# The head of a fused Mamba and mixture-of-experts block: clamps ahead of the convolution, casts ahead of GpSimd's subtractions, one chain per half, unread products on TensorE, later weights loaded last

**Profile.** One profiled execution on the slowest core, in us unless ns is written; L12 is line 12 of the kernel. 1 busy time (PEld: TensorE's weight loads), 2 busy tenths in 40 slices (PEclk: granted clock), 3 DMA queues, 4 the chain that ended last, 5 costly groups with the idle time before them and its releaser, 6 DMA issues.

```text
span 905.9 us, 8835 instructions
## 1 busy us (share of the span) xinstructions
PE 753.2 (83%) x2512; PEld 458.3 (51%) x2512; DVE 764.0 (84%) x1044; ACT 548.4 (61%) x903; POOL 676.7 (75%) x542
## 2 busy tenths in 40 slices
PE   5166536799799997999889979999889989996998
PEld 2022114455455554555555545555445655663886
DVE  5998797979898897989799988889798989965764
ACT  3443646666676757676776656676667666533654
POOL 4565574979977997889879997899878998983000
PEclk9577787799999999999999999999999999997999
DMA  9523231222132231222132213222142214100000
GB/s 332 167 94 115 96 139 46 94 95 83 70 117 96 79 115 71 96 96 105 47 140 96 105 70 116 84 83 105 39 147 96 94 47 163 47 0 1 12 1 13
DMA packets 24129, 81.80 MB, mean 90 GB/s; under 512 B 3152, under 2 KB 3472, under 8 KB 23440
## 3 DMA queue, kind: packets, MB, share of 16 engines
q1 hardware_dynamic: 24080, 81.23, 25.2%
HBM read 78.60 MB, written 2.62 MB: 90 GB/s over the span
## 4 chain that ended last, share of the span: by engine, by line
PE 26%; POOL 26%; DVE 18%; issue 17%; ACT 12%; DMA 0%; DVEq 0%; POOLq 0%; SPq 0%; ACTq 0%
POOL hc L1010 9%; PE gu L352 6%; DVE ring L774 5%; PE gu L354 5%; PE gu L353 5%; ACT ring L565 5%; DVE dbu L762 5%; POOL y L1032 4%; POOL hc L1029 4%; DVE p_tile L781 3%; PE acc L359 3%; POOL p_tile L1010 3%; ACT tok_z L475 2%; PE misc L314 1%; DVE gu_hi L852 1%
## 5 line engine op out<-in xcount | busy, mean ns | idle before, releaser
L774 DVE TENSOR_TENSOR_SCAN ring<-ring,carry,dbu 128x512 f32<-128x512 f32 x256 | 327.2, 1278 | 20.8 <-ACT ring L565 6.4
L1010 POOL TENSOR_TENSOR hc<-ring,c_tile 128x1024 f32<-128x1024 f32 x112 | 265.9, 2374 | 80.7 <-DVE ring L774 72.7
L577 ACT ACTIVATE p_tile<-gu 128x512 f32<-128x512 f32 x256 | 152.4, 598 | 217.5 <-PE gu L354 214.3
L352 PE MATMUL gu<-h_hi,gu_hi 128*128 128x512 f32 x512 | 234.5, 458 | 47.7 <-DVE p_tile L781 26.3
L781 DVE TENSOR_TENSOR p_tile<-gu,p_tile 128x512 f32<-128x512 f32 x256 | 173.5, 678 | 58.2 <-PE gu L354 36.1
L359 PE MATMUL acc<-p_tile,wd 128*128 128x512 f32 x448 | 208.5, 612 | 0.0
L354 PE MATMUL gu<-h_hi,gu_lo 128*128 128x512 f32 x512 | 204.9, 400 | 0.0
L353 PE MATMUL gu<-h_lo,gu_hi 128*128 128x512 f32 x512 | 204.3, 399 | 0.0
L762 DVE TENSOR_TENSOR dbu<-b_tile,du 128x512 f32<-128x512 f32 x256 | 176.4, 689 | 8.6 <-DVE h_lo L802 1.7
L565 ACT ACTIVATE ring<-delta,a_neg 128x512 f32<-128x512 f32 x256 | 162.1, 708 | 10.0 <-issue 9.7
L352 PEld LDWEIGHTS gu<-h_hi,gu_hi 128*128 128x128 f32 x512 | 98.5, 192 | 131.1 <-DVE p_tile L781 69.5
(11 more groups left out here) (114 smaller groups left out, 683.1 us busy)
## 6 DMA issues: line engine op xcount, KB each, us to landing
b_tile<-bc_rows SPq DMA_DIRECT2D x64, 512.0 KB, 3.5
c_tile<-bc_rows SPq DMA_DIRECT2D x64, 512.0 KB, 3.6
ring<-in_w_gu SPq DMA_DIRECT2D x4, 1024.0 KB, 9.8
tok_z<-in_x SPq DMA_DIRECT2D x8, 256.0 KB, 3.9
x<-in_x SPq DMA_DIRECT2D x8, 256.0 KB, 2.8
wd<-in_w_d SPq DMA_DIRECT2D x1, 2048.0 KB, 16.7
out_tokens<-x SPq DMA_DIRECT2D x8, 256.0 KB, 2.0
bc_rows<-x_dbl SPq DMA_DIRECT2D x8, 64.0 KB, 3.2
```

Of the source, the lines that this page charges most:

```text
L352: nc.tensor.matmul(to[:], w_hi, h2_hi[:], start=True, stop=False)
L577: nc.scalar.activation(p_tile[:, b % BLOCKS, :], gu_of(b, 0)[:], ACT.Silu).then_inc(silu_done, 1)
L774: nc.vector.tensor_tensor_scan(h, h, dbu_bank[:], carry[:, c % CB, hf, n:n + 1], ALU.mult, ALU.add).then_inc(scan_step, 1)
L1010: nc.gpsimd.tensor_tensor(hc_of(c, u)[:], ring[:, u % SLOTS], c_tile[:, g % ROW_SLOTS], ALU.mult).then_inc(hc_made, 1)
```

**Timings so far.**

| | before |
|---|---|
| median of 3 runs | 907.35 us |
| the profiled execution's own time, its span | 907.73 us, 905.9 us |
| VectorE busy, PE busy, GpSimd busy, ScalarE busy | 84%, 83%, 75%, 61% |
| one scan (L774), one `dbu` product (L762), VectorE | 1278 ns, 689 ns |
| GpSimd's product with C (L1010) | 2374 ns |
| PE busy in the first six slices of 22.6 us | tenths 5, 1, 6, 6, 5, 3 |
| VectorE in the same six slices | tenths 5, 9, 9, 8, 7, 9 |

**Task.**

```
mod = silu(c) @ wmod                      # six rows: sa, ca, ga, sb, cb, gb
ga, gb = sign * max(abs(.), 0.25)         # the clamps; sign is 2*(v >= 0) - 1
h  = layernorm(x) * (1 + ca) + sa
xs, res = split(h @ W_in)
xc = silu(causal_conv4(xs) + conv_b)
dt, B, C = split(xc @ W_x)
delta = softplus(dt @ W_dt + b_dt)
state[t] = exp(delta * A) * state[t-1] + (delta * xc) * B      # 256 channels x 16 states, 2 x 2048 tokens
x  = x + ga * ((sum_n(state * C) * silu(res)) @ W_out)
h  = layernorm(x) * (1 + cb) + sb
x  = x + gb * sum_over_8_experts((silu(h @ Wg) * (h @ Wu)) @ Wd)
```

**Patch.** VectorE now does both clamps and `w_out_ga` before the first casts and the convolution. GpSimd subtracts experts 0 and 1 as their casts come, and the six others only when all casts are done. Each half has its own chain from z to delta: |z| goes to `log_part`, relu(z) stays in its PSUM bank, and delta of half 1 and its product are made inside unit 0. The exponentials of a half wait for that half's delta alone. ScalarE makes `a_neg` ahead of `take_xdbl`. TensorE makes 11 products of 128 columns at its start and 4 of 512 columns after the input projection, all into a bank that nobody reads. The loads of the residual and of `wd` (2 MB) are issued after those of the first three pairs and of the second chunk's x.

```
@@ sync
-            load_residual(0, None)
-            sp.dma_start(wd[:], w_d).then_inc(wd_in, 16)
             store_bc(0)
             for j in range(3):
                 load_pair(0, j)
             load_x(1)
+            load_residual(0, None)
+            sp.dma_start(wd[:], w_d).then_inc(wd_in, 16)
@@ tensor
+            def keep_busy(count, width, rhs):
+                for _ in range(count):
+                    nc.tensor.matmul(gu_bank[0][:, 0:width], ident[:], rhs, start=True, stop=True)
+            pe.wait_ge(pool_set, 5)
+            keep_busy(11, P, ident[:])
             pe.wait_ge(mod_in, 16 * 2)
...
-            pe.wait_ge(pool_set, 5)
             pre_turn(0, 0)
...
             in_proj(0, 2, 1)
+            keep_busy(4, 2 * D, w_in_sb[:])
             x_proj(0, 3)
@@ scalar
+            def first_z(hf):
+                act.wait_ge(misc_filled, 4 + hf + 1)
+                bias, z = cols[:, hf, K + 1:K + 2], second_bank(0, hf)
+                nc.scalar.activation(log_part[:, hf, :], z[:], ACT.Abs, bias=bias).then_inc(z_abs_made, 1)
+                act.wait_ge(z_abs_made, hf + 1)
+                nc.scalar.activation(z[:], z[:], ACT.Relu, bias=bias).then_inc(z_ready, 1)
+            def first_softplus(hf):
+                act.wait_ge(z_abs_made, hf + 1)
+                nc.scalar.activation(log_part[:, hf, :], log_part[:, hf, :], ACT.Exp, scale=-1.0).then_inc(sp_step, 1)
+                act.wait_ge(sp_step, hf + 1)
+                nc.scalar.activation(log_part[:, hf, :], log_part[:, hf, :], ACT.Ln, bias=1.0).then_inc(sp_ready, 1)
...
-                    act.wait_ge(delta_ready, HALVES * c + HALVES)
+                    act.wait_ge(delta_ready, HALVES * c + (hf + 1 if is_first(c) else HALVES))
...
-            take_xdbl(0, 3)
             nc.scalar.preload_act_table_set(EXP_LN)
             (a_neg: Exp, then Copy with scale -1)
-            take_z(0, 4, 0)
-            take_z(0, 5, 1)
-            softplus(0)
+            take_xdbl(0, 3)
+            first_z(0)
+            first_softplus(0)
+            first_z(1)
             act.wait_ge(act_set, 3)
-            exps(0, 0, 7)
+            exps(0, 0, 0)
+            first_softplus(1)
+            exps(0, 1, 7)
@@ vector
             def first_delta(hf):
+                dve.wait_ge(z_ready, hf + 1)
                 dve.wait_ge(sp_ready, hf + 1)
-                nc.vector.tensor_tensor(delta[:, hf, :], tok_z[:, hf, :], log_part[:, hf, :],
+                nc.vector.tensor_tensor(delta[:, hf, :], second_bank(0, hf)[:], log_part[:, hf, :],
                                         ALU.add).then_inc(delta_ready, 1)
...
-            take_hi(0, 1)
-            for step in (*conv(0, 0), *conv(0, 1)):
-                step()
-            take_hi(2, 7)
             clamp(mod_sb[:, :, 5], gb_sign[:], 6)
             (ga_row, its clamp, w_out_ga)
+            take_hi(0, 1)
+            for step in (*conv(0, 0), *conv(0, 1)):
+                step()
+            take_hi(2, 7)
-            for hf in range(HALVES):
-                first_delta(hf)
-                first_du(hf)
+            first_delta(0)
+            first_du(0)
...
-            for u in range(3):
-                unit(0, u)
+            unit(0, 0, (), [lambda: first_delta(1)], (), [lambda: first_du(1)])
+            unit(0, 1)
+            unit(0, 2)
@@ gpsimd
             for e in range(NE):
-                pool.wait_ge(hi_done, e + 1)
+                pool.wait_ge(hi_done, e + 1 if e < 2 else NE)
                 (gu_lo[:, e] = ring[:, e] - gu_hi[:, e])
```

More of the change, by code:

```diff
@@ L153, in build @@
             sem("h1_ready"), sem("halo_in"), sem("xs_ready"), sem("conv_step"), sem("conv_done"), sem("xc_ready"))
+        z_abs_made = sem("z_abs_made")
         xdbl_ready, z_ready, sp_step, sp_ready, delta_ready, du_ready = (
@@ L744, in first_delta @@
             def first_delta(hf):
+                dve.wait_ge(z_ready, hf + 1)
                 dve.wait_ge(sp_ready, hf + 1)
-                nc.vector.tensor_tensor(delta[:, hf, :], tok_z[:, hf, :], log_part[:, hf, :],
+                nc.vector.tensor_tensor(delta[:, hf, :], second_bank(0, hf)[:], log_part[:, hf, :],
                                         ALU.add).then_inc(delta_ready, 1)
+                dve.wait_ge(delta_ready, hf + 1)
+                dve.sem_inc(misc_drained, 1)
             def first_du(hf):
@@ L862, in _ @@
             clamp(ga_row, ga_sign, 11)
+            dve.wait_ge(small_in, 16 * 6)
             for b in range(B):
```

**Predicted.** VectorE's casts and clamps were taken to bound the head, then the delta chain. Unit 1 10 us earlier, or 12 to 13 if the unread products lift the clock; between them 11.4 us, giving 896.0 us, range 892.5 to 900.0.

**Outcome.** New time over old: 0.9926, so faster.

| | before | after |
|---|---|---|
| median of 5 launches | 906.78 us (905.96 to 907.78) | 902.13 us (896.32 to 903.08) |
| the profiled execution's own time, its span | 907.73 us, 905.9 us | 897.15 us, 895.4 us |
| ratio, 95% interval | | 0.9926, 0.9906 to 0.9945 |

The kernel became faster: by 4.65 us between the medians (0.5%), and by 0.7% in the ratio of the table, which is formed over all launches, the two of 896 and 897 us among them. The single launches matter here: 896.32, 897.15, 902.13, 902.99 and 903.08 us. Two of them are about 10 us faster than before, three about 4 us; the launches of the kernel before lie within 2 us. The profile is of the launch of 897.15 us, at a mean granted clock of 0.944; the one before is of a launch of 907.73 us at 0.932.

The account below looks back on a forecast made before the run.

Parts of the forecast that it names:

- What bounded the head: Before unit 1: VectorE's casts and clamps bind, not the delta chain; after the change unit 1 starts near 36, not 46.08.
- delta, its product and the first dbu 0.7 each: Ahead of the first scan, after four activations on z: three VectorE steps of 0.7 us each, first scan near 31.
- 1.4 us for delta and product of half 1: Inside unit 0: these two VectorE steps add 1.4 us, besides about 0.5 us stopped by the softplus of half 1.
- The clock: In the head's projections: unit 1 10 us earlier with x_proj at clock 0.50, 12 to 13 if unread products lift it.
- GpSimd's lag: In chunk 0: six subtractions take 16 us, first product with C near 39 us, VectorE caught up within six units.
- The 2 MB load: Amid the first units: with GpSimd's lag it could stall chunk 0 until the gain is gone, 910 us.
- way to a slower kernel: Chunk 0 stalls, later chunks fall into a worse interlock of clock and waits: 910 us; chance of slower 0.02.
- The gain passes through the chunks: Behind the head: the gain passes through chunk 0 and shifts everything behind it; 11.4 us taken.

Follow-up runs that it names:

- with no starved step left behind it: The kernel before with only the new order of VectorE and GpSimd, relu(z) left in PSUM and xc copied to PSUM: median 899.77 us, ratio 0.9928.

**Why the prediction was right about the head and wrong about the time.**

The prediction was 896.0 us, within 892.5 to 900.0, a gain of 11.4 us. Measured were 902.13 us as the median of five launches from 896.32 to 903.08, and 900.43 in six more, against 906.78 and 906.38 before: faster, as forecast, but by 4.65 and 5.95 us, and outside the range. The kernel gained because VectorE's casts no longer run beside GpSimd's subtractions. It gained less than forecast because two products of VectorE were moved beside those same subtractions: with them freed, and the rest of the change kept, the gain was 10.2 us.

**What bounded the head: right.** It said that VectorE held up the start of the scan with casts and clamps that ran slowly beside GpSimd's subtractions, and put the first scan of the changed kernel near 31 us and the second unit (unit 1) near 36. With the clamps ahead of the convolution and GpSimd held back, six casts took 3.72 us instead of 12.42, the first scan started at 30.34 us instead of 42.62, and unit 1 at 36.95 instead of 46.08. That is the main cause of the gain. In sizes: the new order of VectorE and GpSimd, with no starved step left behind it, brought 6.4 us (899.77 us against 906.17 before on the same chip). With a starved step left in, the same order brought only 2.5 us (903.9 against 906.38). The chain per half, the earlier `a_neg`, the unread products and the later loads together brought 3.8 us more on top of that.

**The step that failed: "delta, its product and the first dbu 0.7 each", and 1.4 us for delta and product of half 1.** The product meant is `du`, delta times xc, once for each half. Its price is its time with GpSimd standing still (0.70 us at 39.87 us of the kernel before). In the changed kernel both such products fall amid the subtractions, and both their operands, delta and xc, lie in SBUF. In the profile of a launch of 897.15 us they took 1.60 and 2.64 us, 2.8 us more than reckoned. In a second profiled launch they took 1.46 and 2.63 us, and with the loads put back ahead 0.77 and 1.88, so the cost differs by launch. With xc copied to PSUM by ScalarE and read there, both took 0.7 us and five launches took 894.1 to 897.4 us, median 895.93. So these two products cost the changed kernel 4.5 us (against 900.43) to 6.2 us (against 902.13) of median; when each median is taken against the kernel before on its own chip it is 4.3 to 5.6 us, of the 10.2 that the kernel wins without them. That is more than the 2.8 us of the profile, so in launches that were not profiled the wait was probably longer. The kernel without that cost runs at the forecast 896.0 us, and that is in part luck: the forecast was counted down by 11.4 us from 907.35, the kernel before took 906.17 on that chip, and the gain was 10.2.

How bad it can get was seen in the kernel with the new order alone. Its addition for delta read two SBUF tiles, started at 30.69 us and took 6.82 us, to the end of all subtractions, against 0.68 us for the same addition afterwards. If the first product of the changed kernel waits in that way, to the end of the subtractions at 36.36 us (21.98 + 14.38), an estimate from its rows is: product done at 37.0, then dbu, scan, delta, dbu, scan and the product of half 1, each with its time alone (0.7, 1.3, 0.7, 0.7, 1.3, 0.7), unit 1 at 42.4 instead of 36.95, and the launch at 902.6 us. Three of the first five launches took 902.1 to 903.1. In all eight profiles the span ends 858.0 to 860.3 us after the start of unit 1, at mean clocks from 0.932 to 0.945; by that the launch of 903.08 us (span 901.3 us) had its unit 1 at 41.0 to 43.3 us, which agrees. None of the launches above 900.4 us of a kernel with the two products has a profile, so that they wait this long is inferred from what freeing the products brought, not seen. In each of the four sets of launches with these products, the profiled one was the fastest or the second fastest; why is open.

The Trainium skill (page "SBUF — State Buffer", section "Who interferes with whom") says that a VectorE instruction with two SBUF inputs contends with a GpSimd instruction that reads SBUF, while one with at most one SBUF input, outside the modes that use both ports, does not. The traces agree: the dbu product, with one operand in PSUM, took 0.69 us beside GpSimd, the product with two in SBUF 1.60 and 2.64 us. The same page (section "Summary: rules for kernel authors") has the second to issue wait until the first finishes; here the addition of 6.82 us waited through more than two subtractions of about 2.3 us.

**The clock: lifted in part, and not in every launch.** The prediction had 10 us if the unread products did nothing to TensorE's clock and 12 to 13 if they lifted it, and took 11.4, between the two. `x_proj` took 2.47 us in one profiled launch of the changed kernel and 3.56 in another, against 3.75 before and 3.58 with the products left out; the first half of `dt_proj` took 2.04 us in the first and 1.09 in the second, 2.04 before and 1.09 with them left out. Leaving them out moved the first scan and unit 1 by 1.4 to 1.8 us in the profiled launches. With the two `du` products freed, unit 1 came 11.0 us earlier than before (35.05 us against 46.08).

**GpSimd's lag: right that it costs nothing, and smaller than priced.** The prediction had GpSimd's six subtractions at 16 us, its first product with C near 39 us, and let it catch up with VectorE within six units. The subtractions took 14.38 us, with VectorE's casts no longer beside them, the product started at 36.31 us, and GpSimd was waiting for VectorE again at its second unit.

**The 2 MB load: no harm.** The prediction named the later load of `wd`, amid the first units, as part of its way to a slower kernel. With the loads of `wd` and the residual put back ahead, four launches took 897.53 to 903.69 us, as wide apart as those of the changed kernel. In the profile of that kernel VectorE waited 0.79 us for the first rows of B; the times don't show it.

**The gain passes through the chunks: right.** It was 9.1 us at unit 1, 9.7 at the residual of chunk 0, 12.1 at that of chunk 3 and 10.6 at that of chunk 7. What it has above 9.1 us comes with a launch of higher mean clock (0.944 against 0.932) and is not shown to be the change's.

**The range** (892.5 to 900.0) rested on one launch's worth of rows. It had no term for a wait whose length depends on how two engines happen to meet, so a median of 902.13 us fell outside.

**What to carry to other kernels.**

Before a step of VectorE is moved beside GpSimd's work, ask for each operand whether it lies in SBUF or PSUM: one of two in PSUM keeps a `tensor_tensor` at its time alone, 0.7 us here, and two in SBUF can cost ten times that. When the single launches of a kernel lie further apart than those of its parent, look for a wait that depends on phase, and test it by taking the shared thing away; the profiled launch may be one of the fastest, as it was here. Where a whole engine is put in another order, price each moved instruction beside what will then run next to it, not beside what ran next to it before.

**What the runs showed of the hardware that was not expected.**

GpSimd's back-to-back subtractions held a VectorE addition of 0.68 us for 6.82 us, past the ends of two of them until the last was done, and GpSimd was hardly slowed (13.94 us for six, against 14.05 in the kernel where no step of VectorE there read two SBUF tiles). The casts show a milder form: 0.65 us alone, 2.1 us each beside the subtractions. Eleven products of 128 columns at the start of the kernel (1.63 to 6.7 us) were followed by modulation products that took 1.51 us instead of 2.69. Yet the input projection 3 us later, in a stretch with a mean granted clock of 0.70, took 1.93 us for its first half, hardly less than the 2.04 us before. The clock in the head also differed between two launches of the same kernel: `x_proj` took 2.47 us in one and 3.56 in the other.
